# Eight q and k tiles of a chunk pair divided four and four, with the modulation, bias and decoding work moved around them

### Which function is being tuned?

```python
mod = (_silu(L0_c) @ L0_wmod).reshape(L0_c.shape[0], 6, 1, -1)
sa, ca, ga, sb, cb, gb = (mod[:, 0], mod[:, 1], mod[:, 2], mod[:, 3], mod[:, 4], mod[:, 5])
ga = (2 * (ga >= 0) - 1) * jnp.maximum(jnp.abs(ga), 0.25)
gb = (2 * (gb >= 0) - 1) * jnp.maximum(jnp.abs(gb), 0.25)
h = _layernorm(x, axis=-1) * (1 + ca) + sa
x = x + ga * _L0_attn_ref(h, Wqkv, bqkv, Wout, bout, slopes)
h = _layernorm(x, axis=-1) * (1 + cb) + sb
x = x + gb * _L0_ffn_ref(h, gate_W, gate_scales, up_W, up_scales, down_W, down_scales)
...
# linear attention, chunk by chunk, S the state of a head
o_intra = scores(q, k) * decay_mask @ v
o_inter = (q * q_decay) @ S
S_new = blk_decay * S + (k * k_decay).T @ v
```

### What does the change do?

The eight q and k tiles of a pair are computed, biased and split four in the even and four in the odd chunk, and the v tiles then wait for the splits of tiles 4 and 5, whose banks they take. Modulation piece 3 is no longer summed on VectorE: TensorE multiplies all four row blocks of its weights by the vector (`mod_columns_whole`), in chunk 0 after the state is read. Piece 4's columns go from the end of chunk 1 to chunk 2, and its and piece 5's sums are divided and put elsewhere. The state is read before the state update, and the product with v (`read_chunk`) comes after it (in chunk 0, ahead of it). The output bias times its gate goes to GpSimd, its high part to ScalarE. A decode is divided: the bits in the odd chunk, between its two v outputs, the values in the next even chunk, before the product with the mask. In the MLP's first column group the high part of the last down unit is copied at its third step instead of behind its second.

```diff
@@ -196,7 +196,7 @@
         lt_first, hm_first, hhi_first, hlo_first = (sem(n) for n in ("lt_first", "hm_first", "hhi_first", "hlo_first"))
-        bias_done = sem("bias_done")
+        bga_done, bias_hi, bias_done = sem("bga_done"), sem("bias_hi"), sem("bias_done")
         stats2_done, rstd2_done, norm2_done = (sem(n) for n in ("stats2_done", "rstd2_done", "norm2_done"))
@@ -317,7 +317,7 @@
-            return NU * 8 if n > NCH - 3 else n // 2 * 8 + (8, 14)[n % 2]
+            return NU * 8 if n > NCH - 3 else n // 2 * 8 + (8, 12)[n % 2]
@@ -537,8 +537,11 @@
             ln1_rstd(2, 2)
+            pool.wait_ge(gates_done, 1)
             for r in range(2, R):
                 mask_cut(r)
+            pool.wait_ge(in_rows, 32)
+            TT(bga, bga, ga_bc, ALU.mult).then_inc(bga_done, 1)
             ln1_rstd(4)
@@ -740,8 +743,11 @@
                 if n < NCH - 2:
-                    for i in (range(0, 6), range(6, 8))[n % 2]:
+                    for i in (range(0, 4), range(4, 8))[n % 2]:
                         qk_out(n // 2 + 1, i)
+                        if n == 0 and i == 2:
+                            act.wait_ge(bga_done, 1)
+                            nc.scalar.activation(bias16, bga, ACT.Copy, scale=W_SCALE * ATT_SCALE).then_inc(bias_hi, 1)
                         if n == 0 and i < 2:
@@ -825,11 +831,14 @@
                     unit = None
-                    if j == 2 and not first:
+                    if j == 2:
                         unit = (c, UNITS - 1, par)
...
                     q_out(s)
+                    if first and j == 2:
+                        act.wait_ge(lt_done[1], NCH)
+                        act.wait_ge(wo_mm, NCH)
                     if unit:
@@ -876,11 +885,6 @@
                     z_hi(s + 1, 1, pieces)
-                    if start:
-                        act.wait_ge(lt_done[1], NCH)
-                        act.wait_ge(wo_mm, NCH)
-                        for part in range(2):
-                            unit_hi(0, UNITS - 1, 0, part)
@@ -1035,7 +1039,7 @@
-            def decode(i, w, base, k):
+            def decode_bits(i, w, base, k):
@@ -1045,19 +1049,28 @@
                 link(V.tensor_scalar(bits, bits, CODE_MASK, None, ALU.bitwise_and), base, k + 2)
+                return 2
+
+            def decode_values(i, w):
+
+
+                bits = w[:, 1024:2048].bitcast(I32)
                 val = bits.bitcast(F16).rearrange("p (b n two) -> p b n two", b=2, two=2)[:, :, :, 1]
...
                                        ALU.mult).then_inc(wf_done, 1)
-                return 2
-
-            def pre_decode(i):
+
+            def pre_bits(i):
...
                 if i == GU:
-                    dve.wait_ge(gates_done, 3)
-                links[0] += decode(i, wf_pre if i < GU else wf, links[0], 0)
+                    dve.wait_ge(gates_done, 2)
+                links[0] += decode_bits(i, wf_pre if i < GU else wf, links[0], 0)
+
+            def pre_values(i):
+
+                decode_values(i, wf_pre if i < GU else wf)
@@ -1101,25 +1114,27 @@
             v_out(0)
-            lo1(2)
             dve.wait_ge(mod_row, 1)
             guard(ga_bc, ht2[0], ht2[1])
+            lo1(2)
             v_out(1)
...
-                pre, even = divmod(n - PRE_SLOT, 2)
+                pre = (n - PRE_SLOT) // 2
                 if n < NCH - 1:
                     decayed_k(n)
-                if n == 0:
-                    lo1(3)
+                if n == 2:
+                    columns(1)
+                elif n == 4:
+                    mod_sum(5, range(2, KT))
+                elif n > PRE_SLOT and n % 2 == 0:
+                    pre_values(pre)
                 dve.wait_ge(sc_mm, n + 1)
...
                 V.tensor_tensor(pr[:, :], low_banks, mask[:, :], ALU.mult).then_inc(pr_done, 1)
-                if n == 1:
-                    mod_sum(3, range(1, KT))
-                if 4 <= n + 3 < NCH:
+                if n + 3 < NCH:
                     lo1(n + 3)
@@ -1132,19 +1147,11 @@
                     att_lo(0)
-                    split_qk(1, 0)
-                    mod_sum(3, range(1))
-                    split_qk(1, 1)
-                    V.tensor_tensor(bga, bga, ga_bc, ALU.mult).then_inc(gates_done, 1)
-                    split_qk(1, 2)
-                    dve.wait_ge(gates_done, 2)
-                    dve.wait_ge(wo_f, KT)
-                    link0(V.tensor_scalar(bias16, bga, W_SCALE * ATT_SCALE, None, ALU.mult))
-                    split_qk(1, 3)
+                    for i in range(4):
+                        split_qk(1, i)
+                    dve.wait_ge(bias_hi, 1)
                     V.scalar_tensor_tensor(bias16[64:P, :], bga[64:P, :], W_SCALE * ATT_SCALE, bias16[64:P, :], ALU.mult,
                                            ALU.subtract).then_inc(bias_done, 1)
-                    split_qk(1, 4)
-                    split_qk(1, 5)
                 if n == 1:
@@ -1166,17 +1173,19 @@
                     v = n // 2 + 1
-                    for i in (range(0, 6), range(6, 8))[n % 2]:
+                    for i in (range(0, 4), range(4, 8))[n % 2]:
                         split_qk(v, i)
-                if n in (1, 3):
-                    mod_sum((4, 5)[n // 2])
-                if even == 0 and 0 <= pre <= GU:
-                    pre_decode(pre)
                 if n < NCH - 2 and n % 2 == 1:
+                    if n == 1:
+                        mod_sum(4, range(2))
                     v_out(n + 1)
+                    if n == 1:
+                        mod_sum(4, range(2, KT))
+                    elif n == 3:
+                        mod_sum(5, range(2))
+                    else:
+                        pre_bits(pre)
                     v_out(n + 2)
-                if n == 1:
-                    columns(1)
@@ -1259,7 +1268,9 @@
                 dve.wait_ge(wlo_done, U * 2)
-                return decode(i, wf, base, k)
+                k = decode_bits(i, wf, base, k)
+                decode_values(i, wf)
+                return k
@@ -1270,7 +1281,8 @@
                         lo2(NCH - 3)
-                        pre_decode(UNITS - 1)
+                        pre_bits(UNITS - 1)
+                        pre_values(UNITS - 1)
                         k = links[0] - base
@@ -1332,18 +1344,31 @@
-                pe.wait_ge(colsum_done, 3 * j + 3)
+                pe.wait_ge(colsum_done, 2 * j + 3)
                 T_.matmul(B[6 + j], ones[:, :], colsum[3 * j + 2], start=True, stop=True).then_inc(mod_mm, 1)
...
-                pe.wait_ge(colsum_done, j + 1)
+                pe.wait_ge(colsum_done, j + 1 - j // 4)
                 for k in range(KT):
...
                     ins = T_.matmul(B[(5, 7)[ln]][:, col:col + 1], w, ones[:, 0:1], start=True, stop=True)
+                ins.then_inc(col_mm, 1)
+
+            def mod_columns_whole(j, ln):
+
+                pe.wait_ge(in_wmod[j % 3], 16 * (j // 3 + 1))
+                pe.wait_ge(silu_done, 1)
+                for k in range(KT):
+                    col = j % 3 * KT + k
+                    for q in range(KT):
+                        w = wm_in[j % 3][:, q, k * P:(k + 1) * P]
+                        if ln == 1:
+                            w = wm_in[j % 3][:, q, :].rearrange("p (j q two) -> p j two q", j=2, two=2)[:, k // 2, k % 2, :]
+                        ins = T_.matmul(B[(5, 7)[ln]][:, col:col + 1], w, sil[:, q:q + 1], start=q == 0, stop=q == KT - 1)
                 ins.then_inc(col_mm, 1)
@@ -1466,7 +1491,7 @@
-            def read_out(n):
+            def read_state(n):
@@ -1476,6 +1501,9 @@
                                   qd[n // 2 % 2][rows, k, n % 2 * C:(n % 2 + 1) * C], start=(k == 0), stop=False, skip_group_check=True)
+
+            def read_chunk(n):
+
                 pe.wait_ge(pr_done, n + 1)
@@ -1489,15 +1517,18 @@
                 if 1 < n < NCH - 1:
-                    if n == 2:
-                        pe.wait_ge(col_done, 2)
                     if n == 5:
                         pe.wait_ge(mod_row, 2)
-                    ln2(n - 2)
+                    if n > 2:
+                        ln2(n - 2)
                 if state:
                     transpose_k(n)
+                if n == 2:
+                    mod_columns(4, 1)
                 scores(n)
-                if n == NCH - 1:
+                if n == 2:
+                    pe.wait_ge(col_done, 2)
+                if n in (2, NCH - 1):
                     ln2(n - 2)
@@ -1508,29 +1539,31 @@
                     out_proj(n - 1)
-                if state:
-                    state_update(n)
                 if n == 0:
                     pe.wait_ge(mod_row, 1)
-                read_out(n)
-                if n == 1:
-                    mod_columns(3, 1)
+                read_state(n)
+                if n == 0:
+                    mod_columns_whole(3, 1)
+                elif state:
+                    state_update(n)
+                read_chunk(n)
+                if n == 0:
```

(8 more changed lines are left out.)

### Where does the old version spend its time?

The page is one execution under the profiler, slowest core; times in us unless marked ns, Lnnn a source line. Parts: engine busy times, 40 slices in busy tenths (PEclk is TensorE's granted clock), DMA queues, the critical chain, the costliest instruction groups (busy, mean ns, idle before and its releaser), DMA issues.

```text
span 1173.8 us, 29386 instructions
## 1 busy us (share of the span) xinstructions
PE 1143.5 (97%) x11804; PEld 975.1 (83%) x11804; DVE 952.3 (81%) x1548; ACT 624.4 (53%) x1192; POOL 417.0 (36%) x477
## 2 busy tenths in 40 slices
PE   5899999999999999999999999999999999999998
PEld 4666677676888888888888888888888888888887
DVE  8987877778878797889779877988797789779654
ACT  7535555555655555555545545555454556555442
POOL 1322345446334243335224422434242434235000
PEclk9999999999999999999999999999999999999999
DMA  9400111123001010011001101101010111000011
GB/s 353 168 2 3 55 52 46 39 67 146 21 19 37 19 38 30 25 37 37 18 20 37 37 20 35 37 19 36 20 37 18 36 31 43 18 19 1 14 59 73
DMA packets 26208, 53.40 MB, mean 45 GB/s; under 512 B 2032, under 2 KB 4080, under 8 KB 25840
## 3 DMA queue, kind: packets, MB, share of 16 engines
q1 hardware_dynamic: 26096, 51.93, 13.1%
HBM read 44.06 MB, written 7.86 MB: 44 GB/s over the span
## 4 chain that ended last, share of the span: by engine, by line
PE 90%; DVE 7%; ACT 2%; issue 1%; POOL 0%; ACTq 0%; POOLq 0%
PE banks L1546 48%; PE banks L1557 24%; PE banks L1359 4%; PE banks L1361 4%; PE banks L1360 4%; DVE mp L1119 2%; PE banks L1483 1%; PE banks L1477 1%; PE banks L1351 1%; PE banks L1653 1%; DVE wa L981 1%; PE banks L1465 0%; PE banks L1346 0%; DVE stage L936 0%; PE banks L1438 0%
## 5 line engine op out<-in xcount | busy, mean ns | idle before, releaser
L1546 PE MATMUL banks<-h,wb 128*128 (+1 forms) x2688 | 299.1, 273 | 2.0 <-ACT banks L791 1.5
L1546 PE MATMUL banks<-h,wa 128*128 (+1 forms) x2688 | 299.3, 273 | 1.0 <-ACT banks L791 1.0
L1546 PEld LDWEIGHTS banks<-h,wb 128*128 128x128 f16 x2688 | 262.5, 98 | 33.6 <-ACT banks L791 2.1
L1546 PEld LDWEIGHTS banks<-h,wa 128*128 128x128 f16 x2688 | 262.6, 98 | 32.6 <-ACT banks L791 1.3
L1233 DVE SCALAR_TENSOR_TENSOR mp<-mp,banks 128x512 f32<-128x512 f32 x128 | 84.6, 686 | 53.0 <-ACT mp L815 50.5
L1192 DVE SCALAR_TENSOR_TENSOR xs<-banks,xs 128x512 f32<-128x512 f32 (+1 forms) x124 | 98.5, 815 | 1.5 <-PE banks L1557 1.5
L1359 PE MATMUL banks<-wa 128*128 128x256 f16 (+1 forms) x320 | 95.4, 298 | 2.1 <-DVE wa L1082 2.0
L1360 PE MATMUL banks<-wa 128*128 128x256 f16 (+1 forms) x320 | 95.4, 298 | 0.0
L1361 PE MATMUL banks<-wa 128*128 128x256 f16 (+1 forms) x320 | 95.3, 298 | 0.0
L449 POOL TENSOR_TENSOR ht<-ht 128x256 f32<-128x256 f32 x28 | 20.4, 729 | 200.8 <-DVE ht L1049 200.8
L1557 PE MATMUL banks<-wa,mp 128*128 128x256 f16 x672 | 91.7, 273 | 0.0
(11 more groups left out here) (202 smaller groups left out, 2206.5 us busy)
## 6 DMA issues: line engine op xcount, KB each, us to landing
stage<-codes SPq DMA_DIRECT2D x48, 256.0 KB
stage<-scales SPq DMA_DIRECT2D x48, 256.0 KB
h<-wmod SPq DMA_DIRECT2D x6, 1024.0 KB, 12.7
xs<-x SPq DMA_DIRECT2D x8, 512.0 KB, 12.8
out<-xs SPq DMA_DIRECT2D x16, 256.0 KB, 2.3
wa<-w SPq DMA_DIRECT2D x2, 1792.0 KB, 7.4
h<-wqkv SPq DMA_DIRECT2D x3, 1024.0 KB, 14.2
w<-wb SPq DMA_DIRECT2D x4, 448.0 KB, 3.0
```

The source lines that it names most:

```text
L1546: ins = T_.matmul(out_, w[ws], h[hs], start=start and m == 0 and th == 0 and k == 0, stop=False, skip_group_check=True)
```

### How long did it take before?

| | us |
|---|---|
| median of 3 runs (1175.81 to 1180.4) | 1177.48 |
| the profiled execution | 1175.56 |
| its span | 1173.8 |
| TensorE (PE) busy | 1143.5 (97%) |
| VectorE (DVE) busy | 952.3 (81%) |
| ScalarE (ACT) busy | 624.4 (53%) |
| GpSimd (POOL) busy | 417.0 (36%) |

### Faster or slower?

About level: a run takes 0.26% more time than it did.

The changed kernel takes 1181.17 us (median of 7 runs, 1179.23 to 1181.31) against 1177.23 us before: ratio 1.0026, 95% interval 1.0013 to 1.0038. It is slower by a quarter of a per cent. The forecast was 1175 us in a range of 1170 to 1180.

A forecast was written before the change was run, and what follows sets the result against it. TensorE was taken to set the pace in the first 280 us, with the MLP unchanged but for one pair of copies; 2 + 2.4 + 0.5 - 2.5 gave about 2.5 us saved, 1175 us, range 1170 to 1180 us.

The forecast's parts named there:

- the state's waits would go: Steady chunks: the state update's other waits go because the state is read ahead of it; 2.4 us saved over 12 chunks.
- an even chunk would wait 0.3 to 0.4 us before the next scores: Steady part: shorter even chunks leave TensorE waiting before the following scores, in seven chunks; 2.5 us lost.
- The other side that the prediction named: Even chunks set by GpSimd, ScalarE, VectorE chain, stalling 1.2 us each, start gaining nothing: 1185 us; chance of slower 0.08.
- the bracket to which it gave 0.8: Whole kernel: time within half a per cent of the kernel before, chance 0.8.
- the start would gain 2 us: First two chunks: stalls of 4.3 us and 1.5 us idle go, less 3.1 us of matmuls and 0.7 us; net 2 us.
- the two stalls: Chunk 1: VectorE waits of 1.83 us before the scores and 2.44 us before the state update, both expected to go.
- the split of the output weights: Start: TensorE starts the first tiles later, which may hold up this split by about 0.7 us.
- The MLP's start: Start of the MLP: the moved copies recover part of a 1.0 us wait, say 0.5 us.

### Why was the prediction wrong?

The main cause of the slower time is that the decoded values of the MLP weights, moved from the odd chunk to the start of the even one, delay a chain over GpSimd and VectorE whose end the next scores need, in an even chunk that the division of the q and k tiles four and four had made 2.6 us shorter for TensorE. The traces show it directly: the scores that follow the four decoding even chunks waited 1.45, 1.46, 1.47 and 1.04 us, and 0.38, 0.38, 0.38 and 0.81 with the values moved back. With the values moved back (and the bits with them to ahead of both v outputs) the changed kernel took 1174.61 us instead of 1181.17; with the division alone back at six and two, 1174.86; with both undone its ratio to the kernel before was 0.9937 instead of 1.0026. By these ratios the rest of the change gains 0.63%, the division takes back 0.28%, the late values 0.33%, and the two together 0.28% more: 0.26% slower in sum. The uncertainty is 0.2% for the first share, some 0.25% for the next two and 0.3% for the last, so that the two harm each other is read from the traces and not from the times: over the ten chunks from 3 to 13 the division alone cost 1.45 us, the late values alone 2.48, and both 5.28, 1.35 more than the sum.

- **That the state's waits would go** (2.4 us in twelve chunks): right. The waits of the state update fell from 4.8 us to 0.3, with the 2.44 us one of chunk 1 among them, and with division and values both undone the ten chunks from 3 to 13 took 156.52 us instead of 159.20.
- **That an even chunk would wait 0.3 to 0.4 us before the next scores, 2.5 us in all**: right for the division, wrong in sum. The division alone on the kernel before waited 0.38 us, and so did chunks 3 and 5 of the changed kernel. But behind the four even chunks that decode values it was 1.04 to 1.47 us. The step that failed: the decoded values (1.2 us of VectorE) were named as standing before the product with the mask, and their price was put inside the 0.3 to 0.4 us. Who reads them was not followed. GpSimd sums them ahead of the layer norm's work in its program order, and VectorE's normalisation came 7.69 us behind a product with the mask that was itself late; with the values back it came 6.56 us behind, 2.26 us earlier in all. The ten chunks from 3 to 13 took 161.80 us where the kernel before took 159.20, 2.6 us lost net, where 0.1 us was forecast to be lost over all steady chunks.
- **The other side that the prediction named**, a chain over GpSimd, ScalarE and VectorE that sets the even chunks, was what happened, at 1.04 to 1.47 us in four chunks and not 1.2 in seven. The prediction held it to lead to 1185 us and gave 0.08 to a kernel slower by more than half a per cent; the measured 0.26% lies in the bracket to which it gave 0.8, but outside its range of times. The trace of before had what was needed to price it: in chunks 6 and 7 VectorE waited for GpSimd's reciprocal deviation (0.72 and 1.13 us), and the sums' place in GpSimd's order stands in the code.
- **That the start would gain 2 us**: it gained 0.1. One of the two stalls (1.83 us, before the scores of chunk 1) stayed at 1.77. VectorE's load was off it, but the division had put the last split at the very end of the chunk: with the tiles back at six and two it was 0.67 us. The output projection behind it started 0.72 us late, which the prediction had allowed for (0.7), though on account of the split of the output weights: GpSimd had ended that at 57.6 us, and the projection started at 59.82, 0.2 us behind VectorE's decayed k. The product with the mask of chunk 0 came 1.94 us earlier, which was not in the sum: GpSimd's cuts of the mask, now behind the gate, no longer ran beside two normalisations on VectorE, which took 1.00 us together instead of 2.88, and VectorE's next split started 1.79 us earlier. No run moved the cuts of the mask alone. Against it the 16 one-column matmuls took 5.12 us and not 4.1, and TensorE's clock stood at 0.50 from 44.3 to 51.1 us. The product cost more by what followed it than by its own time. With 4 of the 16 left, chunk 0 took 13.03 us instead of 18.40 at a clock of 1.00, 5.4 us less, of which 3.1 are the matmuls by their time at full clock; the rest is the clock, less a wait of 0.43.
- **The end of the first stage was not in the sum.** The fifth unit of decoded values now comes in chunk 14, which has no tiles: GpSimd's four sums start at 272.35 us, its reciprocal deviation ends at 279.0, and TensorE stood still for 1.74 us; its clock was then at 0.50 from 279.8 to 283.2 us. From chunk 13 to the MLP the changed kernel took 33.40 us, and 30.64 with the values back: 2.8 us.
- **The MLP's start**: 0.5 us forecast, 1.0 us gained. The wait of 1.0 us for a copy went in full.

Summed with the sizes that the traces show, by the starts of VectorE's product with the mask, -0.1 up to chunk 2, +3.7 from there to chunk 12, +3.1 to the MLP and -1.0 in it give the 5.7 us between the two profiled spans; by the starts of TensorE's scores the middle two are 2.8 and 4.0. The medians lie 3.9 us apart: the traced execution of before had a mean clock of 1.000 and lay 1.7 us under its median. The result lies 1.2 us outside the range.

On the clock, the rows show two levels and nothing between them but stretches that hold both. The Trainium skill ("TensorE: Matmul & The Clock Gate", section "What's actually happening") says that the throttled state is the default and that activity releases it; the trace agrees on the way back, with 1.00 again from 51.1 us, 1.8 us after the matmuls of 256 columns had begun at 49.28. The fall to 0.50 at 44.3 us came while the profile showed TensorE busy without a gap, on one-column matmuls. The same page (section "HAM oscillation — how this bites in real kernels") warns that waits for data bring the clock down between bursts; here it stood at 0.50 at 54 us after TensorE had been idle since 50.7 us in the kernel that summed piece 3 on VectorE again.

Open: how the cost of the late values divides between the steady chunks and the end of the stage is known from the traces alone, since no run moved the fifth unit's values by themselves. How much of the gain at the start with six and two is the wait and how much the time at which the clock fell is open too: with both undone the same two chunks took 35.26 us, with six and two alone back 33.76.

### What carries over to other kernels?

When an operation is moved to a later point, follow its readers through each engine's program order before pricing it: 1.2 us on an engine with room cost the critical path 1.1 us in each of three even chunks here, because another engine did its sums ahead of work that the critical chain needed. Two steps that use up the same slack can cost more together than apart (here 1.35 us more over ten chunks, by the traces), so measure the corners (0.9937, 0.9965, 0.9970, 1.0026) and not one undo alone. A pace that is even over alternating stages is worth keeping: taking 2.6 us from one and giving it to the other cost 0.14% (0.04 to 0.24) with nothing else changed. A trace can also be one of the lucky ones: look at its time among the other executions before reading a stage off it.

### What did the runs show of the hardware?

- Two normalisations on VectorE (128x512 float32, from which a mean is subtracted before a multiplication) took 1.47 and 1.49 us while GpSimd multiplied the mask (128x512 float32), and some 0.54 us each in the changed kernel, where GpSimd was idle beside them.
- Matmuls of one column with fresh float32 weights count as busy but were followed by the lower clock: 0.50 from 44.3 us, 2.3 us after they began, and still so 4 us after they had ended. Four such matmuls (1.10 us) in place of 16 brought no fall.
- The clock falls at different times for the same work: the 16 matmuls were followed by a half clock from 44.3 to 51.1 us in the changed kernel and from 46.2 to 49.6 us in the same kernel with the tiles back at six and two, in profiles whose first 44 us are nearly the same.
- A wait of 1.74 us at the end of the attention stage, behind a stretch of small matmuls, was followed by 3.4 us of half clock, and one of 2.35 us at the same place in another kernel by as much; waits of 1.81 and 2.32 us there in two more kernels by none.
